# Order of the maximum products and the first score pair in TensorE's attention step

### Which function is being tuned?

```python
q = split(x @ Wq); k = split(x @ Wk); v = split(x @ Wv)      # 16 heads, 8 wide
scores = jnp.einsum('bhqd,bhkd->bhqk', q, k) / jnp.sqrt(jnp.float32(HD))
scores = jnp.where(causal, scores, -jnp.inf)
weights = jax.nn.softmax(scores, axis=-1)                    # needs each row's maximum
ctx = jnp.einsum('bhqk,bhkd->bhqd', weights, v)
```

### What was edited?

In each step the first part of the maximum products is issued before the first score pair instead of behind it. Nothing else moves, and no instruction is added or left out.

```diff
                         for b in range(first + count * part // 2, first + count * (part + 1) // 2):
                             max_pair(L, g + ahead, b)
 
+                max_pairs(0)
                 scores(L, g, u, 0)
-                max_pairs(0)
                 if rows_of(g, u):
                     max_rows(L, *rows_of(g, u))
                 if u >= LAG:
```

### Where does the old version spend its time?

The page is one execution under the profiler, slowest core; times in us unless marked ns, Lnnn a source line. Parts: engine busy times, 40 slices in busy tenths (PEclk is TensorE's granted clock), DMA queues, the critical chain, the costliest instruction groups (busy, mean ns, idle before and its releaser), DMA issues.

```text
span 1235.9 us, 19301 instructions
## 1 busy us (share of the span) xinstructions
PE 954.4 (77%) x7264; PEld 340.0 (28%) x7264; DVE 806.1 (65%) x1082; ACT 710.7 (58%) x1368; POOL 155.2 (13%) x319
## 2 busy tenths in 40 slices
PE   6577777777777777796777877777777778799996
PEld 3221212222121213363212221212122123344544
DVE  8988788687878862347986777588878753310402
ACT  2145777677777766643345677577767766522321
POOL 2100002012000211221000020002011300100000
PEclk9577999999999989998678798799999989999998
DMA  5640000001000000007100010100001000000000
GB/s 193 213 157 14 28 21 14 27 14 34 14 27 21 14 1 2 1 8 235 34 1 27 14 34 3 37 15 21 14 27 34 2 1 1 1 1 0 18 1 17
DMA packets 38028, 41.42 MB, mean 34 GB/s; under 512 B 4272, under 2 KB 36272, under 8 KB 37808
## 3 DMA queue, kind: packets, MB, share of 16 engines
q1 hardware_dynamic: 36080, 32.79, 8.6%
q10 hardware_dynamic: 1856, 7.42, 1.6%
HBM read 26.16 MB, written 13.63 MB: 32 GB/s over the span
## 4 chain that ended last, share of the span: by engine, by line
PE 68%; DVE 14%; ACT 13%; issue 3%; DMA 1%; POOL 0%; POOLq 0%; SPq 0%; DVEq 0%; ACTq 0%
PE OT L664 22%; PE ST L645 14%; ACT work L897 12%; PE MX L611 11%; DVE maxp L1042 10%; PE ST L831 9%; PE MX L617 2%; PE MX L768 2%; PE MX L717 1%; PE ST L782 1%; PE ST L820 1%; PE ST L627 1%; PE ST L570 1%; PE MX L736 1%; DVE X L1087 1%
## 5 line engine op out<-in xcount | busy, mean ns | idle before, releaser
L897 ACT ACTIVATE work<-ST 128x512 f32<-128x512 f32 (+1 forms) x1152 | 593.3, 572 | 294.0 <-PE ST L645 289.9
L1042 DVE TENSOR_REDUCE maxp<-MX 128x2 f32<-128x1024 f32 (+2 forms) x576 | 654.3, 1163 | 163.7 <-PE MX L617 90.4
L664 PE MATMUL OT<-work,Vq 128*32 128x512 f32 (+3 forms) x2560 | 321.8, 583 | 2.1 <-POOL work L482 2.1
L645 PE MATMUL ST<-Qn,Kn 51*128 51x512 bf16 (+3 forms) x768 | 133.8, 366 | 110.6 <-ACT work L897 110.6
L611 PE MATMUL MX<-Kn,Qn 48*128 48x512 bf16 (+3 forms) x768 | 145.6, 382 | 31.4 <-DVE maxp L1042 23.5
L645 PE MATMUL ST<-Qr,Kr 51*128 51x512 bf16 (+3 forms) x512 | 92.6, 368 | 81.5 <-ACT work L897 81.3
L831 PE MATMUL ST<-work,W 128*128 128x512 f32 x256 | 110.2, 592 | 0.0
L611 PE MATMUL MX<-Kr,Qr 48*128 48x512 bf16 (+3 forms) x512 | 97.2, 385 | 6.9 <-DVE maxp L1042 6.0
L479 POOL TENSOR_TENSOR waited<-mhalf 128x4 f32<-128x4 f32 x96 | 19.1, 199 | 607.9 <-ACT work L897 607.9
L645 PEld LDWEIGHTS ST<-Qn,Kn 51*128 51x128 bf16 x768 | 37.0, 98 | 190.2 <-ACT work L897 157.8
L664 PEld LDWEIGHTS OT<-work,Vq 128*32 128x32 f32 x2560 | 58.7, 113 | 96.3 <-issue 54.6
(11 more groups left out here) (107 smaller groups left out, 653.3 us busy)
## 6 DMA issues: line engine op xcount, KB each, us to landing
Kr<-k_all SPq DMA_DIRECT2D x64, 96.0 KB, 2.4
Qn<-q_all SPq DMA_DIRECT2D x48, 96.0 KB, 2.3
Kn<-k_all SPq DMA_DIRECT2D x48, 96.0 KB, 2.4
W<-pack ACTq DMA_DIRECT2D x1, 3658.0 KB, 15.1
q_all<-O SPq DMA_DIRECT2D x8, 384.0 KB, 2.7
k_all<-O SPq DMA_DIRECT2D x8, 384.0 KB, 3.3
q_all<-O SPq DMA_DIRECT2D x8, 256.0 KB, 3.0
k_all<-O SPq DMA_DIRECT2D x8, 256.0 KB, 3.3
```

The source lines that it names most:

```text
L645: mm = pe.matmul(ST[:, (n + h) % RING, col:col + CH - t0], K[rows, a, tile * P:(tile + 1) * P], Q[rows, a, at + t0:at + CH], start=True, s ...
L664: mm = pe.matmul(OT[32 * j:32 * j + 32, t0:CH], Vq[:, tile, j, :], probs[:, u % SLOTS, j, col:col + CH - t0], start=(tile == 0), stop=(u i ...
L897: act.activation(probs[:, u % SLOTS, j, 0:WIDTH[u]], ST[:, n % RING, 0:WIDTH[u]], ACT.Exp).then_inc(s_exp, 1)
L1042: dve.reduce_max(maxp[:, c % 2, 4 * i:4 * i + 4, k].rearrange("p (a h) -> p h a", h=2) [:, :, a0:a0 + heads], MX[:, 2 * (n % 2):2 * (n % 2 ...
```

### How long did it take before?

| | before |
|---|---|
| median of three runs | 1228.82 us (1225.43 to 1236.83) |
| profiled execution, own time | 1237.68 us |
| span of the profile | 1235.9 us |
| TensorE matmul busy | 954.4 us (77%) |
| VectorE busy | 806.1 us (65%) |
| ScalarE busy | 710.7 us (58%) |
| granted TensorE clock, mean | 0.923 |

### What happened to the run time?

The kernel now needs 4.1% less time.

With the first maximum products ahead of the first score pair the kernel takes 1183.51 us (median of four runs, 1179.58 to 1186.11), against 1232.82 us for the kernel before in the same set of runs: 0.959 of the time, 95% interval 0.951 to 0.967, or 49 us less.

What follows compares the result with a forecast made beforehand. A TensorE-ScalarE loop, with no engine saturated, was taken to pace attention: 224 steps times 0.25 us make 56 us, less a third for VectorE about 39 us, giving 1190 us, range 1165 to 1220.

Steps and rivals of the forecast that it cites:

- a loop between TensorE and ScalarE: Attention's plain step: no engine saturated; loop of 2.83 us, against 2.16 us of exponentials and 2.32 us of VectorE reductions.
- The 28 opening steps: Attention: about 28 opening steps carry several maximum products each, go at VectorE's pace and were left out of the gain.
- the product is on that loop in the old order and off it in the new one: Attention step: the first maximum product, 0.31 us of issue, moves into TensorE's 0.69 us idle time waiting for ScalarE.
- The size of one step: Attention step: sums follow the score pair by 0.25 to 0.3 instead of 0.54 us; loop shrinks about 0.25 us.
- The number of steps: Attention: of 288 steps, 36 without maximum products and about 28 opening ones gain nothing; the other 224 make 56 us.
- The third taken off for VectorE: Attention: VectorE, busy 76% of the 230 to 460 us stretch, sometimes holds the product; a third off the 56 us.
- The forecast's 39 us: Whole kernel: gain left from 56 us after a third is taken off, giving 1190 us.
- The feared way to slower: Attention: product waiting for VectorE holds scores, ScalarE runs dry; 0.1 us in 224 steps, 1251 us; slower over 1%: 0.06.

### Why was the prediction right?

The change was forecast at 1190 us, between 1165 and 1220; it took 1183.51 us, 49 us less than the kernel before. The main cause is that the first maximum product left the loop that sets the step's length and went into an idle time of TensorE. In a plain step (all 512 queries, one maximum product in each of its two parts), at the full clock of 2.4 GHz, the way from the first score pair to the sums fell from 0.54 to 0.32 us and the step from 2.83 to 2.61 us. The rest of the loop stayed: 1.22 us from the sums to the second score pair and 1.07 us from there to the next step's first one.

- **That a loop between TensorE and ScalarE, and no saturated engine, sets the pace: right for the plain step.** With VectorE's reductions cut to half their columns (662 instead of 1163 ns each) the old order's plain step stayed at 2.83 us, and TensorE waited 0.69 us for ScalarE in it as before. The 28 opening steps, the first 14 of each layer, go at VectorE's pace, as forecast: in the profiles they took 25.3 us less with the halved reductions, and 2.2 us more, not less, with the change; most of them ran partly at the low clock.
- **That the product is on that loop in the old order and off it in the new one: right.** Issued twice, the product cost the old order 0.21 us a step and made the kernel 1267.73 us (1.029 of before); in the new order the plain step stayed at 2.61 us and the kernel took 1181.83 us, no more than with the product issued once. With the product moved behind the sums instead, still between the two score pairs, the plain step was 2.83 us again, although the sums followed the first score pair after 0.32 us. So the place between the first and the second score pair is what costs, not the sums' own place. The Trainium skill, "TensorE: Matmul & The Clock Gate", section "Step-by-step: what each phase is for", says that matmuls stay in program order and only weight loads are pulled ahead. The trace agrees: in the kernel before, VectorE's reduction that frees the product's buffer ended at 416.38, and the product at 416.83 still came behind the score pair that had waited until 416.60.
- **The size of one step: 0.25 us forecast, 0.22 us measured.** The forecast let the sums follow the score pair after 0.25 to 0.3 us once the product was gone. They follow after 0.32 us, about what lay between the product and the sums before (0.31 us). What left the loop is the 0.22 us from the score pair to the product. The Trainium skill, "TensorE: Matmul & The Clock Gate", section "Back-to-back issue gap", gives N / 2.4 + 2.5 ns for the gap behind an isolated matmul of N columns at the full clock, which for 512 columns makes an estimate of 0.216 us. A product is two matmuls of 512 columns that start 3 ns apart in the trace, and its 0.22 us agree.
- **The number of steps: 224 forecast, 200 gained.** The forecast took from the 288 steps the 36 without maximum products and the 28 opening steps. It kept 24 steps that have a second maximum product and no first one; where these run at full clock they kept their time (18 steps, less than 0.1 us in all). The other 200 steps are the ones that became shorter, 173 of them at full clock in both traces, by 39.7 us in all, 0.23 us each on average.
- **The third taken off for VectorE, about 17 us: too much.** It rested on VectorE being busy 76% of the stretch, which is its reductions alone; with its other work it was 79%. The wait of the products for VectorE did double (from 111.5 to 224.0 us at the weight loads, from 29.5 to 61.0 us at the matmuls), but little of it lengthened a step: at full clock the stretch in which the moved product now runs grew by 4.2 us, against 43.6 us saved ahead of the sums. For the order alone, 200 steps times 0.23 us make an estimate of 46 us. The forecast's 39 us come near it because too many steps at too much each stand against too large a deduction, and that is luck.
- **What the forecast did not have: the clock.** In the profiled pair 17.5 of the 58.0 us that the attention's steps lost lie in steps partly at the 1.2 GHz level. Of the 200 steps 27 are among them, and at 0.23 us each they would account for 6 us; so by estimate some 11 us of the 58.0 us went with the clock. That the clock is not the main cause is shown by the steps at full clock in both traces (40.5 us less, all in steps with a first-part product). Executions with nearly the same mean granted clock say so too: 1237.40 us at 0.917 before, 1183.82 and 1186.11 us at 0.919 after. And the old order with doubled products had less of the low level than the kernel before, 97.3 against 144.0 us in attention, and was slower all the same.
- **The feared way to slower (the product blocked by VectorE holds the scores) did not come about in this order** at a size that matters: the 4.2 us above are for 227 steps together. It is real in another order. With the product moved behind the sums, 25 steps at full clock grew by 24.0 us because a product that waited for VectorE held the second score pair.

### What carries over to other kernels?

Where an in-order engine waits at the same place in every step for another engine, put into that wait whatever work does not depend on it; what counts is not how much the engine works but which of its instructions lie between the two ends of the loop. Check that the moved work's own wait (here for VectorE) ends before the one that it fills, or it holds what stands behind it. And compare steps at the same granted clock before believing a total: with the product behind the sums the plain step at full clock was as long as before and the kernel 13% slower, and 133.6 of the 159.7 us by which its attention grew lie in steps partly or wholly at the low clock.

### What did the runs show of the hardware that was not expected?

The clock can sit at its 1.2 GHz level for a long time although TensorE has work all along. In the kernel with the first-part products behind the sums (span 1396.3 us, mean granted clock 0.825) the stretches by window show this (the first spans the start of the second layer's attention); columns are the stretch, its length, busy us of PE, PEld, DVE, ACT and POOL with instruction counts, then the granted clock, the DMA share and GB/s:

```profile
669.00:716.00 47.00, 32.91 (x199) 8.46 (x199) 32.98 (x34) 14.39 (x28) 2.93 (x7) 0.50 0.12 36
280.00:307.00 27.00, 22.73 (x148) 6.66 (x148) 11.59 (x20) 12.06 (x23) 2.92 (x7) 0.50 0.08 26
315.00:340.00 25.00, 19.21 (x164) 4.95 (x166) 18.86 (x22) 18.64 (x37) 1.66 (x5) 1.00 0.08 26
```

From 280 to 307 us TensorE's matmuls are busy 84% of the time (22.73 of 27 us) at half clock, and behind the wait of 1.68 us (from 279.3 us on) in which the clock fell, the longest idle time of TensorE is 0.77 us; from 315 to 340 us they are busy 77% at full clock. A stretch of the low level in the second layer (27.3 us, from 1027.1 us on) likewise begins while TensorE waits 1.69 us for the negated maximum:

```profile
1028.46 0.48 PE L627 MATMUL ST<-ident,nmax 128*12 128x128 bf16 x3 [1.69 <-DVE nmax L1058]
```

The kernel before has such waits too (2.05 us before its stretches of 23.9 and 17.1 us of low clock at 669.6 and 785.6 us) and has 144.0 us of that level in attention, against 442.5 us here. What sets this order apart in its trace is that products wait for VectorE between the two score pairs of a step: 61.3 us over the whole attention, against 14.9 us in the kernel before. Each of the 34 stretches of the low level that begin within its attention does so during a wait of TensorE for VectorE of 0.6 us or more, or shortly behind one; of the 16 in the kernel before 11 do. There are 75 such waits in its attention and 16 in that of the kernel before. That these waits brought the clock down is not shown, and no run separates them from the order.
